# Edge rows lifted into PSUM by ScalarE and added there in four steps

## What was changed

- `DN` (sums) and `PM` (MLP) share one PSUM bank `BK`; the freed bank is `LIFT`.
- ScalarE copies the edge rows of a group of four tiles into `LIFT` (`lift`); VectorE adds `LIFT` and the gathered rows into `S`. A chunk has four such groups, placed between VectorE's other work. The next lift waits for the addition of the last one.
- ScalarE copies the sums into the table (`merge_copy`), all but the first column, which VectorE still merges.
- VectorE's two register loads of a turn stand between the scans; the carry's two operations become one; the statistics of the hidden layer stand between the two halves of the weighting.
- TensorE waits for the merge before it transposes the window's rows, after two groups of the gap instead of three, and waits for `ys` before the sums.

```diff
-        DN = pb("DN")
-        PM = pb("PM")
+        BK = pb("BK")
+        DN, PM = BK[:, 0:2 * P], BK[:, 2 * P:4 * P]
+        LIFT = pb("LIFT")
...
+            def lift(c, g):
+                if c.last:
+                    act.wait_ge(s_tail, 16 * 3)
+                else:
+                    act.wait_ge(s_ea[c.slot], 16 * c.rounds(SLOTS))
+                wait_count(act, s_add, c.k * GROUPS + g)
+                a, b = c.spans[g]
+                act.activation(LIFT[:, 0:(b - a) * P], S[:, c.msg, a:b, :].rearrange(tiles_flat), ACT.Copy).then_inc(s_lift, 1)
...
+            def merge_copy(c):
+                act.wait_ge(s_sum, c.k + 1)
+                wait_count(act, s_o2, c.k)
+                wait_count(act, s_agg, c.k)
+                nb = act.value_load(of(nbi, c.k), min_val=0, max_val=N)
+                act.activation(tab[:, :, bass.ds(nb + 1, P - 1)], dn[:, :, 1:P], ACT.Copy).then_inc(s_mcp, 1)
...
                 if w.exists():
                     hidden_activate(w.k)
+                if m.exists():
+                    merge_copy(m)
+                if n.exists():
+                    lift(n, 0)
                 if c.exists():
                     carry_factor(c)
-                    exponentials(c, range(0, min(2, c.groups)))
+                for g in range(2):
+                    if n.exists() and g + 1 < n.groups:
+                        lift(n, g + 1)
+                    if c.exists():
+                        exponentials(c, range(g, g + 1))
                 if n.exists():
+                    for g in range(3, n.groups):
+                        lift(n, g)
                     relu(n)
...
-                v.tensor_tensor(carry[:, c.slot, 0:1], before, caps[:, 0:1], ALU.min).then_inc(s_cm, 1)
...
-                v.tensor_tensor(carry[:, c.slot, 1:2], carry[:, c.slot, 0:1], Mb[:, c.par, 0:1], ALU.subtract).then_inc(s_gap, 1)
+                v.scalar_tensor_tensor(carry[:, c.slot:c.slot + 1], cap[:, c.u % CAPS, 0:1], before, Mb[:, c.par, 0:1],
+                                       ALU.min, ALU.subtract).then_inc(s_gap, 1)
...
-                for a, b in c.halves:
-                    v.tensor_tensor(S[:, c.msg, a:b, :], S[:, c.msg, a:b, :], S[:, c.row, a:b, :], ALU.add).then_inc(s_add, 1)
+                for a, b in c.spans[g:g + 1]:
+                    v.wait_ge(s_lift, c.k * GROUPS + g + 1)
+                    v.tensor_tensor(S[:, c.msg, a:b, :], S[:, c.row, a:b, :],
+                                    LIFT[:, 0:(b - a) * P].rearrange("p (j c) -> p j c", c=H), ALU.add).then_inc(s_add, 1)
...
                 v.scalar_tensor_tensor(tab[:, :, bass.ds(nb, 1)], tab[:, :, bass.ds(nb, 1)], fac[:, c.slot:c.slot + 1],
-                                       dn[:, :, 0:1], ALU.mult, ALU.add)
-                v.tensor_copy(tab[:, :, bass.ds(nb + 1, P - 1)], dn[:, :, 1:P]).then_inc(s_mrg, 1)
+                                       dn[:, :, 0:1], ALU.mult, ALU.add).then_inc(s_mrg, 1)
```

More of the change, by code:

```diff
@@ L95, in build @@
         capw = cap[0:RB, CAPS - 1, 0:NB * P].rearrange("r (b p) -> r b p", b=NB)
-        carry = sb("carry", [P, SLOTS, 2])
+        carry = sb("carry", [P, SLOTS])
         fac = sb("fac", [P, SLOTS])
@@ L175, in build @@
         s_g = [sem(f"gathered{q}") for q in range(SLOTS)]
+        s_lift = sem("edge_rows_lifted")
         s_add = sem("rows_added")
@@ L182, in build @@
         s_scan = sem("scans_done")
-        s_cm = sem("carry_min_done")
         s_gap = sem("carry_gap_ready")
@@ L191, in build @@
         s_mrg = sem("chunk_merged")
+        s_mcp = sem("sums_copied")
         s_tab0 = sem("tables_cleared")
@@ L280, in build @@
         tiles_flat = "p j c -> p (j c)"
-        dn = DN[:, 0:2 * P].rearrange("p (a n) -> p a n", a=2)
+        dn = DN.rearrange("p (a n) -> p a n", a=2)
         def of(t, k):
@@ L487, in turn @@
                 else:
-                    gp.wait_ge(s_add, 2 * (c.k - RING + 1))
+                    gp.wait_ge(s_add, GROUPS * (c.k - RING + 1))
                 gp.sem_inc(s_turn_gp, 1)
@@ L542, in _ @@
             act.activation(negI[:, :], ident[:, :], ACT.Copy, scale=-1.0).then_inc(s_idt, 1)
+            def lift(c, g):
[6 more added lines that the diff above has]
+                act.activation(LIFT[:, 0:(b - a) * P], S[:, c.msg, a:b, :].rearrange(tiles_flat), ACT.Copy).then_inc(s_lift, 1)
             def relu(c):
                 for n, (a, b) in enumerate(c.halves):
-                    act.wait_ge(s_add, 2 * c.k + n + 1)
+                    act.wait_ge(s_add, c.k * GROUPS + -(-b // 4))
                     act.activation(S[:, c.msg, a:b, :], S[:, c.msg, a:b, :], ACT.Relu).then_inc(s_relu, 1)
@@ L558, in carry_factor @@
                 act.wait_ge(s_gap, c.k + 1)
-                act.activation(fac[:, c.slot:c.slot + 1], carry[:, c.slot, 1:2], ACT.Exp).then_inc(s_fac, 1)
+                act.activation(fac[:, c.slot:c.slot + 1], carry[:, c.slot:c.slot + 1], ACT.Exp).then_inc(s_fac, 1)
             def exponentials(c, groups):
@@ L601, in hidden_activate @@
                 for h in range(2):
-                    ins = act.activation(h2[:, h, :], PM[:, 256 + 128 * h:384 + 128 * h], ACT.Relu,
+                    ins = act.activation(h2[:, h, :], PM[:, H * h:H * (h + 1)], ACT.Relu,
                                          bias=lncol[:, 1, h:h + 1], scale=lncol[:, 0, h:h + 1])
@@ L625, in turn @@
                     hidden_normalise(m.k, m.par)
+            for g in range(GROUPS):
+                lift(Chunk(0, 0), g)
             relu(Chunk(0, 0))
@@ L628, in _ @@
             logits(Chunk(0, 0), 1)
+            act.wait_ge(s_nb, 1)
+            act.wait_ge(s_tab0, 1)
             turns(act, turn, LOOPS - 1)
@@ L763, in carry_gap @@
                 v.wait_ge(s_scan, c.k + 1)
-                v.wait_ge(s_cm, c.k + 1)
-                v.tensor_tensor(carry[:, c.slot, 1:2], carry[:, c.slot, 0:1], Mb[:, c.par, 0:1], ALU.subtract).then_inc(s_gap, 1)
[L767 to L773, removed]
-                for a, b in c.halves:
-                    v.tensor_tensor(S[:, c.msg, a:b, :], S[:, c.msg, a:b, :], S[:, c.row, a:b, :], ALU.add).then_inc(s_add, 1)
@@ L777, in weight, with add_rows @@
-            def weight(c):
-                for n, (a, b) in enumerate(c.halves):
+                before = Mb[:, 1 - c.par, CE - 1:CE]
+                v.scalar_tensor_tensor(carry[:, c.slot:c.slot + 1], cap[:, c.u % CAPS, 0:1], before, Mb[:, c.par, 0:1],
+                                       ALU.min, ALU.subtract).then_inc(s_gap, 1)
+            def add_rows(c, g):
+                if g == 0:
+                    v.wait_ge(s_g[c.slot], 16 * (T * c.rounds(SLOTS) - (T - c.tiles)))
+                    v.sem_inc(s_turn_dve, 1)
+                for a, b in c.spans[g:g + 1]:
+                    v.wait_ge(s_lift, c.k * GROUPS + g + 1)
+                    v.tensor_tensor(S[:, c.msg, a:b, :], S[:, c.row, a:b, :],
+                                    LIFT[:, 0:(b - a) * P].rearrange("p (j c) -> p j c", c=H), ALU.add).then_inc(s_add, 1)
@@ L779, in weight, with merge @@
+            def weight(c, n):
+                for a, b in c.halves[n:n + 1]:
                     v.wait_ge(s_exp, c.k * GROUPS + -(-b // 4))
                     v.tensor_tensor(S[:, c.msg, a:b, :], S[:, c.msg, a:b, :], ex[:, c.par, a:b, :], ALU.mult).then_inc(s_p, 1)
-            def merge(c):
-                v.wait_ge(s_sum, c.k + 1)
+            def merge(c, nb):
+                v.wait_ge(s_mcp, c.k + 1)
                 v.wait_ge(s_fac, c.k + 1)
-                nb = v.value_load(of(nbi, c.k), min_val=0, max_val=N)
@@ L794, in wait_own, with ratio_parts @@
                 v.sem_inc(s_turn_dve, 1)
-            def aggregate(w, base):
+            def ratio_parts(w, base):
                 D = tab[:, 0, bass.ds(base, P)]
@@ L800, in aggregate, with denominator_inverse @@
                 v.scalar_tensor_tensor(oT[:, 2, :], D, SMEPS, tab[:, 1, bass.ds(base, P)], ALU.mult, ALU.add).then_inc(s_num, 1)
+            def denominator_inverse(w):
                 v.wait_ge(s_den, w + 1)
                 v.reciprocal(oT[:, 1, :], oT[:, 0, :]).then_inc(s_rec, 1)
+            def aggregate(w):
                 v.wait_ge(s_num, w + 1)
@@ L841, in turn @@
                     forward_scan(c)
+                if m.exists():
+                    nb = v.value_load(of(nbi, m.k), min_val=0, max_val=N)
+                    base = v.value_load(of(nbc, m.k), min_val=0, max_val=N - P)
+                if c.exists():
                     backward_scan(c)
@@ L844, in turn @@
                 if n.exists():
-                    add_rows(n)
+                    add_rows(n, 0)
                 if m.exists():
-                    merge(m)
+                    merge(m, nb)
                 if w.exists():
                     finish(w.k, w.par, w.u % XW)
+                if n.exists():
+                    add_rows(n, 1)
                 if m.exists():
                     wait_own(s_mrg, m.k + 1)
```

(32 more changed lines are left out.)

## What the kernel has to compute

```python
hn  = relu((h - bn_mean) * rsqrt(bn_var + 1e-5) * bn_weight + bn_bias)
msg = relu(hn[src] + edge_attr) + 1e-7
logits = msg * t
seg_max = segment_max(logits, dst)
ex    = exp(logits - seg_max[dst])
denom = segment_sum(ex, dst)
agg   = segment_sum(msg * ex / (denom[dst] + 1e-16), dst)
y = (agg + hn) @ W1 + b1
y = relu(layernorm(y) * ln_weight + ln_bias) @ W2 + b2
out = x + h + y
```

## The kernel as it stood

| | before |
|---|---|
| time, median of 3 runs | 1245.34 us (1243.49 to 1245.37) |
| the profiled execution's own time | 1245.0 us |
| its span | 1243.2 us |
| VectorE busy | 1091.8 us (88%) |
| TensorE busy (matmul) | 971.9 us (78%) |
| GpSimd busy | 875.1 us (70%) |
| ScalarE busy | 630.8 us (51%) |
| chain that ended last: VectorE / issue / TensorE / ScalarE | 59% / 15% / 13% / 4% |

### Its profile

How to read it: one execution, slowest core, us unless ns; L and a number is a source line. 1 busy time by engine, 2 the same in 40 slices (tenths; PEclk the granted TensorE clock), 3 DMA queues, 4 the chain that set the end, 5 groups by cost and what they waited for, 6 DMA issues and landing times.

```text
span 1243.2 us, 20726 instructions
## 1 busy us (share of the span) xinstructions
PE 971.9 (78%) x6178; PEld 749.8 (60%) x6178; DVE 1091.8 (88%) x1488; ACT 630.8 (51%) x1405; POOL 875.1 (70%) x851
## 2 busy tenths in 40 slices
PE   0006788888888888888888888888888888888894
PEld 0005565766666665767666766657666677667572
DVE  7937799999999999999999999999999989999972
ACT  4502455454545555555545455555545465555543
POOL 6467777777777777777777777777777777777300
PEclk9998899899999999899999899999999989999996
DMA  8351445454444444444544444444544444444300
GB/s 250 152 161 52 136 126 143 120 156 123 141 130 132 136 125 138 122 141 124 151 127 133 125 135 136 124 138 125 154 117 145 134 127 136 125 136 124 100 21 7
DMA packets 173442, 159.53 MB, mean 128 GB/s; under 512 B 19811, under 2 KB 151411, under 8 KB 173411
## 3 DMA queue, kind: packets, MB, share of 16 engines
q1 hardware_dynamic: 146819, 104.66, 28.7%
q0 software_dynamic: 26592, 54.51, 15.7%
HBM read 148.81 MB, written 10.29 MB: 128 GB/s over the span
## 4 chain that ended last, share of the span: by engine, by line
DVE 59%; issue 15%; PE 13%; DVEq 5%; ACT 4%; POOL 3%; DMA 2%; ACTq 0%; SPq 0%; POOLq 0%
DVE zM L751 16%; DVE MM L759 16%; DVE S L780 9%; PE MT L952 5%; POOL S L491 3%; DVE oT L802 3%; PE MT L950 3%; DVE S L775 2%; PE DN L959 2%; PE DN L961 2%; DVEq L852 2%; DVEq L785 2%; DVE st L814 1%; DVE OH L742 1%; ACT MM L511 1%
## 5 line engine op out<-in xcount | busy, mean ns | idle before, releaser
L491 POOL DMA_INDIRECT S<-hn_rows,gidx x831 | 842.6, 1014 | 269.6 <-issue 252.3
L959 PE MATMUL DN<-OH,ex 128*128 128x128 f32 x1662 | 329.2, 280 | 13.7 <-DVE S L780 13.6
L961 PE MATMUL DN<-OH,S 128*128 128x128 f32 x1662 | 325.2, 278 | 0.0
L959 PEld LDWEIGHTS DN<-OH,ex 128*128 128x128 f32 x1662 | 256.8, 195 | 22.4 <-DVE S L780 22.4
L961 PEld LDWEIGHTS DN<-OH,S 128*128 128x128 f32 x1662 | 256.2, 195 | 0.0
L751 DVE TENSOR_TENSOR_SCAN zM<-cap,MM,zM 128x1920 f32<-128x1920 bf16 (+1 forms) x56 | 234.0, 4179 | 9.9 <-PE zM L939 6.1
L952 PE MATMUL MT<-MM,negI 128*128 128x512 f32 (+1 forms) x444 | 232.2, 606 | 0.0
L759 DVE TENSOR_TENSOR_SCAN MM<-cap,zM 128x1920 f32<-128x1920 bf16 (+1 forms) x56 | 230.2, 4110 | 0.0
L565 ACT ACTIVATE ex<-MT 128x512 f32<-128x512 f32 x222 | 120.0, 567 | 141.1 <-PE MT L952 141.1
L950 PEld LDWEIGHTS MT<-ident,MM 128*128 128x128 f32 x831 | 105.6, 149 | 132.9 <-issue 107.8
L939 PE MATMUL zM<-ident,MM 128*128 128x128 f32 x831 | 120.4, 290 | 61.3 <-ACT MM L554 60.6
(11 more groups left out here) (106 smaller groups left out, 869.9 us busy)
## 6 DMA issues: line engine op xcount, KB each, us to landing
S<-in_edge_attr SPq DMA_DIRECT2D x55, 960.0 KB
cap<-cap_row SPq DMA_DIRECT2D x56, 480.2 KB, 3.9
S<-hn_rows,gidx POOLq DMA_INDIRECT x831
xw<-xh_rows SPq DMA_DIRECT2D x56, 64.0 KB, 1.8
hw<-hn_rows SPq DMA_DIRECT2D x56, 64.0 KB
out_rows<-res SPq DMA_DIRECT2D x56, 64.0 KB
S<-in_x SPq DMA_DIRECT2D x4, 768.0 KB, 7.3
xh_rows<-S SPq DMA_DIRECT2D x4, 768.0 KB, 3.9
```

The costliest lines, as they stand in the source:

```text
L491: gp.indirect_dma_start(S[:, c.row, j, :], None, hn_dram[:, :], bass.IndirectOffsetOnAxis(ap=gidx[:, c.slot, j:j + 1], axis=0)).then_inc(s ...
L959: pe.matmul(DN[:, 0:P], ex[:, c.par, j, :], OH[:, c.par, j, :], start=(j == 0), stop=(j == c.tiles - 1), skip_group_check=True)
L961: ins = pe.matmul(DN[:, P:2 * P], S[:, c.msg, j, :], OH[:, c.par, j, :], start=False, stop=(j == c.tiles - 1), skip_group_check=True)
```

## Forecast, written ahead of the run

VectorE was taken to set the pace before; the new loop, with the first lift behind projection and copy, was 10.4 + 0.3 + 9.2 + 1.7 = 21.6 us. Less luck, 1.65 us over 56 turns gave about +92: 1337 us (1270 to 1375).

## Measured

Change in run time: +6.9%.

The changed kernel took 1329.88 us (median of 4 runs, 1328.58 to 1330.73) against 1244.41 us of the kernel before. The ratio is 1.069, with a 95% interval of 1.067 to 1.071: 85 us more, or 1.5 us a turn over 56 turns.

What follows compares the result with a forecast made beforehand.

Steps and rivals of the forecast that it cites:

- The direction and the time: Whole kernel: 1337 us, between 1270 and 1375; chances 0.83 for slower, 0.05 for the same, 0.12 for faster.
- From the sums' start to the projection's end, 9.2 us: TensorE's sums begin at 602.32 us and the projection ends at 611.53; the copy of the sums must wait for it.
- Register load, copy and lift, 1.7 us from projection to first addition: ScalarE after the projection: exposed register load 0 to 0.7 us, copy of the sums 0.4, first lift 0.57.
- The first addition's wait: VectorE: the first addition starts about 1.5 us after the carry is ready, where before it started at once.
- From the first addition to the end of the weighting, 10.4 us: VectorE's stretch, 9.85 us before; two more addition starts and up to three short waits, statistics now ahead of the second weighting.
- From the weighting's end to the sums' start, 0.3 us: The 0.3 us term of the new loop's sum, between VectorE's stretch and the sums; the prediction does not explain it.
- The kernel before at 19.75 us a turn: Kernel before: VectorE takes 19.75 us for a turn of one chunk, the base the new loop is compared with.
- the four terms: Parts of the new loop: addition to weighting 10.4 us, then 0.3, sums to projection 9.2, projection to addition 1.7.
- the forecast's loop of 21.6: New turn through VectorE, TensorE and ScalarE: 10.4 + 0.3 + 9.2 + 1.7 = 21.6 us, 1.85 us above 19.75.
- some luck in ordering: Allowance that lowers the loss from 1.85 to 1.65 us a turn.
- VectorE alone sets the pace before, so that half the removed work could bring 1210 us: Strongest faster case: load hidden, additions without waits, sums sooner; half of 1.3 us a turn gained, 1210 us; faster had 0.12.

## Looking back

### Why the kernel became slower, and what the prediction had of it

The main cause is the place of the first lift in ScalarE's queue. It stands behind the copy of the sums, which stands behind the output projection (they share a bank) and a register load. VectorE is ready 1.7 to 1.95 us earlier in two turns of three, and about 3 us earlier in the third, where TensorE's sums began at half clock. Moving that one lift to the front of ScalarE's turn took the kernel from 1329.9 to 1266.2 us, 64 of the 85 us lost. Moving only the register load to the front took it to 1297.9. Taking the lift and the shared bank out, with all else of the change kept, took it to 1235.7, below the 1242.7 us of the kernel before on that chip. Lift and bank went together there, so the two are not told apart.

Why the copy has to wait for a projection that writes other columns: the Trainium skill, "PSUM — Partial Sum Buffer", section "PSUM bank collisions raise a hardware error", says that two engines must not be in one bank, in the same 32 partitions, at once, even at different columns. No run here drops that wait while the bank is shared, so none shows a collision; the trace shows the order, with the copy 0.70 to 0.81 us behind the projection in every turn.

Point by point:

- **The direction and the time.** Forecast were 1337 us, within 1270 to 1375, and 0.83 for slower; measured were 1329.9.
- **From the sums' start to the projection's end, 9.2 us.** Measured 9.2 to 9.3 us (661.72 to 670.93, 640.91 to 650.22), but 10.5 us in every third turn (682.71 to 693.25), where the granted clock was 0.50 in the first 2.5 us of the sums. The forecast had no term for TensorE's clock.
- **Register load, copy and lift, 1.7 us from projection to first addition.** Measured 1.72 us (650.22 to 651.94). The load was given as 0 to 0.7 us; moving it ahead of the waits closed the gap behind the projection from 0.81 to 0.18 us, so it is 0.63. The first addition's wait was given as 1.5 us; it was 1.7 to 1.95 us, and about 3 in every third turn.
- **From the first addition to the end of the weighting, 10.4 us. This term was mis-sized:** 9.72 us (651.94 to 661.66). I allowed too much for the waits between the steps; two of them are 0.33 us and the last one is zero.
- **From the weighting's end to the sums' start, 0.3 us. Mis-sized too, the other way in slow turns:** 0.06 us in a turn at full clock (661.66 to 661.72), but 1.1 us behind transposes at half clock (639.79 to 640.91).
- **The kernel before at 19.75 us a turn.** That is its common turn; twenty turns from 301.62 to 703.15 us average 20.08. Eighteen turns after, from 317.05 to 706.19 us, average 21.62. At full clock the four terms measure 20.7 us (9.72, 0.06, 9.21 and 1.69), 0.9 us less than the forecast's loop of 21.6, and turns at half clock bring the mean back up. So that agreement is luck, and "some luck in ordering" stood in for the higher mean of before.
- **VectorE alone sets the pace before, so that half the removed work could bring 1210 us. This step failed:** GpSimd's 720 gathers between 200 and 1150 us took 1.016 us each and 0.305 to the next, 19.8 us for 15, and waited for no other engine, so both engines ran at nearly one pace. Without lifts the kernel stopped at 1235.7 us, with additions waiting for gathers. The gathers of the kernel before:

```profile
L491 POOL DMA_INDIRECT S<-hn_rows,gidx x720 | 731.8, 1016 | 219.4 <-issue 219.4
```

Left open is how the last 20 us, those that stay with the lift moved to the front, divide. In that kernel turns last 20.48 us, merges wait for a carry factor behind the copy, and the scan waits for transposes that run partly at half clock. These belong to one loop, and no run took out the clock by itself. The kernel before had such stretches too, and one could pass at little cost there: in its turn from 522.46 us the granted clock was 0.63 in the first 2.5 us of the sums, but the first addition started 1.1 us before the projection ended (531.06 against 532.18), and the turn took 19.8 us.

### What to carry to other kernels

Work handed to a less busy engine is free only if that engine can do it before the receiver needs it: look at what stands ahead of it in the queue, not at the busy share. Here two uses put into one PSUM bank, to free another, made ScalarE's copy wait for TensorE's projection, and everything behind the copy in ScalarE's list waited too. Before shortening the engine that seems to set the pace, work out the rate of the next one: here the gathers were at 19.8 us a turn, and with the lift and the shared bank undone the rest of the change gained 0.6%.

### What was unexpected in the hardware

- **A register load on ScalarE behind its waits cost 0.63 us.** The copy started 0.81 us after the projection with it and 0.18 us without. Put ahead of the waits, where ScalarE waits for TensorE anyway, the load cost nothing that the trace shows.
- **With one copy more a turn, and its wait, VectorE stopped about 3.5 us at the turn of its loop.** This was the kernel with the copy back on VectorE (1542 VectorE instructions in all against 1486); in the changed kernel VectorE has no such stop. The Trainium skill, "Runtime: NRT & Kernel Launch", section "Instruction fetch mechanics", says that a branch taken to code outside the fetched window has to wait for a fetch. The stops fit that, at one in six turns: at each of the seven, two packets of the DMA queue that carries instructions start (at 594.83 and 596.47 us for the stop from 595.03 to 598.51), and the kernel before has no such packet between 350 and 1140 us. The trace does not say for which engine they come, so the cause is not shown. The changed kernel has such packets too, but they did not slow it: the two turns around its loop's end take 21.2 and 22.7 us, together as much as 20.9 and 23.0 elsewhere.
- **Behind the same idle of 1.23 us the transposes ran in some turns at a granted clock near 0.5 and in others at full clock.** Fifteen of them took 3.42 us in the one case and 2.26 in the other, and a scan waited 0.9 us for those at half clock. Where ScalarE had no lifts to do, scans waited 11.7 us over 50 turns, against 24.2 us over 49 with the first lift and the register load in front.
- **Gathers took longer beside additions that read both operands from SBUF.** The first of these rows is from the kernel before, the second from the kernel after, each beside VectorE's first addition of a turn:

```profile
611.96 1.85 POOL L491 DMA_INDIRECT S<-hn_rows,gidx  x1 [0.30 <-issue]
...
652.13 0.95 POOL L493 DMA_INDIRECT S<-hn_rows,gidx  x1 [0.30 <-issue]
```

Between 200 and 1150 us, 57 gathers of the kernel before ran beside such additions and no other long VectorE instruction; they took 1.61 us on average. In the kernel after, 90 ran beside additions with one operand in PSUM, and took 0.94 us, as they do beside none. With the lift undone and the additions still in four steps, 82 took 1.07 us. So the pace of the gathers goes in part by where VectorE's operands lie.
